# Denominator and numerator of the mixing stage summed in PSUM by TensorE, and a split layer normalization

### Which function is being tuned?

```python
x = layernorm(x + attention(x))                       # gated delta rule, 32 heads
x = layernorm(x + wkv(time_decay, time_first, k=x, v=ctx))
x = layernorm(x + moe(x))

# wkv, in exact arithmetic, per batch row and feature (a running maximum keeps it in range):
#   den_t = sum_{s<t} exp(-(t-1-s)*exp(time_decay)) * exp(k_s)       + exp(time_first + k_t)
#   num_t = sum_{s<t} exp(-(t-1-s)*exp(time_decay)) * exp(k_s) * v_s + exp(time_first + k_t) * v_t
#   y_t   = num_t / den_t

# moe: routing, then 32 experts of width 96 and 16 of width 128
logits = x @ gate_w.T
rw = softmax(logits); sel = top_k(sigmoid(logits), 4)
w = rw[sel] / rw[sel].sum()
a = silu(x @ Wg) * (x @ Wu) * w       # per expert
out = a @ Wd                          # large + 0.05 * small
```

### What does the change do?

- The term exp(time_first + k) is computed by ScalarE with time_first as a bias (ekf). GpSimd multiplies ek and ekf by the values (ekv, ekvf).
- TensorE opens two PSUM banks with a matmul; VectorE's scans overwrite them; TensorE then adds ekf and ekvf on top by matmuls with the identity. Reciprocal and product go by feature tile, and so do the matmuls that transpose the result back.
- A layer normalization now centers x first, and multiplies by the inverse deviation in an instruction of its own. After the second one only the centered x is transposed; the inverse deviation is applied later: in ScalarE's Exp and Silu as a scale, in the routing weights, in the limits of the scores, and by a scaled identity for the residual.
- The logits come after the first of the three terms of the first gate tile. The routing has fewer steps.
- GpSimd computes the second power ahead of the splits of up 1. Fewer keep_clock calls are made.

The declarations of tiles and semaphores are left out.

```diff
@@ -1103,23 +1103,16 @@
     def weigh(self, act, f):
 
         act.wait_ge(self.clamped, 1)
-        f(self.first[:], self.u, ACT.Exp).then_inc(self.first_set, 1)
-
-
-LN_STEPS = 5
-
-
-def layer_norm(v, dve, acc, x, stats, mv, rstd, ln, done, meanwhile=None):
+
+
+def layer_norm(v, dve, acc, x, stats, mv, rstd, ln, done, centered):
 
     v.bn_stats(stats[:], x).then_inc(ln, 1)
     dve.wait_ge(ln, done + 1)
     v.bn_aggr(mv[:], stats[:]).then_inc(ln, 1)
     dve.wait_ge(ln, done + 2)
     v.tensor_scalar(rstd[:], mv[:, 1:2], LN_EPS, None, ALU.add).then_inc(ln, 1)
-    if meanwhile:
-        meanwhile()
-    dve.wait_ge(ln, done + 4)
-    v.tensor_scalar(acc[:], x, mv[:, 0:1], rstd[:], ALU.subtract, ALU.mult).then_inc(ln, 1)
+    v.tensor_scalar(acc[:], x, mv[:, 0:1], None, ALU.subtract).then_inc(centered, 1)
 
 
 def layer_norm_power(pool, rstd, powers, ln, done):
@@ -1127,13 +1120,19 @@
     pool.tensor_tensor(rstd[:], rstd[:], powers[:, BG * HG:BG * HG + 1], ALU.pow).then_inc(ln, 1)
 
 
+def layer_norm_scale(v, dve, acc, rstd, ln, done, centered, n):
+    dve.wait_ge(centered, n)
+    dve.wait_ge(ln, done + 4)
+    v.tensor_scalar(acc[:], acc[:], rstd[:], None, ALU.mult).then_inc(ln, 1)
+
+
 TERMS = ((0, 0), (0, 1), (1, 0))
 NSPLIT = 8
 
 SPLITS = [x for x in MOE_ORDER if x[0] != "down"]
 EARLY_HI = (2, 3, 6)
 EARLY = 6
-WARM_START, WARM_MIX, WARM_NORM, WARM_TOKENS = 5, 12, 5, 1
+WARM_START, WARM_MIX, WARM_NORM = 5, (2, 1, 3), 3
 
 
 POOL_SPLITS = {("gate", 1), ("up", 1), ("gate", 2), ("up", 2)}
...
@@ -1257,25 +1264,35 @@
             last = tr(kbank[:, k * S:k * S + S], acc[:, k * P:k * P + P], ident)
         last.then_inc(k_tr, 1)
         mm(dbank[:, 0:D], ident, acc[:], start=True, stop=False)
-        keep_clock(WARM_MIX)
-        pe.wait_ge(y_step, 1)
+        for bank in (bbank, abank):
+            last = mm(bank[:, 0:KT * R], ident, const[:, 0:KT * R], start=True, stop=False)
+        last.then_inc(added_to, 1)
+        keep_clock(WARM_MIX[0])
+        for n, bank, part, ready, step in ((2, bbank, ekf, ekf_done, den_step), (3, abank, ekvf, ekvf_done, num_step)):
+            pe.wait_ge(ready, 1)
+            pe.wait_ge(scan_done, n)
+            for k in range(KT):
+                last = mm(by_scan(bank)[:, k, 0:S], ident, part[:, k], start=False, stop=(k == KT - 1))
+            last.then_inc(step, 1)
+            keep_clock(WARM_MIX[n - 1])
         for k in range(KT):
+            pe.wait_ge(y_step, k + 1)
             last = mm(dbank[:, k * P:k * P + P], num[:, k, :], ident, start=False, stop=(k == KT - 1))
         last.then_inc(y_tr, 1)
         keep_clock(WARM_NORM)
-        pe.wait_ge(ln, LN2)
+        pe.wait_ge(centered, 2)
         for bank in (hibank, tbank):
             for k in range(KT):
                 last = tr(bank[:, k * S:k * S + S], acc[:, k * P:k * P + P], ident)
             last.then_inc(x_tr, 1)
-        mm(dbank[:, 0:D], ident, acc[:], start=True, stop=False)
-        keep_clock(WARM_TOKENS, ubank[0])
-        pe.wait_ge(x_ev, 1)
-        pe.wait_ge(mix.loaded, 16 * mix.nload)
-        for k in range(KT):
-            last = mm(hbank[1][:, 0:NE], xT[:, k, :], gate[:, k, :], start=(k == 0), stop=(k == KT - 1))
-        last.then_inc(logit_done, 1)
         pe.wait_ge(x_hi, 1)
+
+        def logits():
+            pe.wait_ge(x_ev, 1)
+            pe.wait_ge(mix.loaded, 16 * mix.nload)
+            for k in range(KT):
+                last = mm(hbank[1][:, 0:NE], xT[:, k, :], gate[:, k, :], start=(k == 0), stop=(k == KT - 1))
+            last.then_inc(logit_done, 1)
 
         def inner(kind, c):
 
...
@@ -1286,6 +1303,8 @@
             bank, read = (gbank, sg_done) if kind == "gate" else (ubank, h_done)
             wait_count(pe, read, c - 1)
             for x, y in TERMS:
+                if (kind, c) == ("gate", 0) and y == 1:
+                    logits()
                 if (kind, c) == ("gate", 0) and x == 1:
                     pe.wait_ge(x_lo, 1)
                 for k in range(KT):
@@ -1314,6 +1333,9 @@
             if c < NT:
                 inner("gate", c)
                 inner("up", c)
+            if c == 0:
+                pe.wait_ge(scaling_set, 1)
+                mm(dbank[:, 0:D], scaling[:], acc[:], start=True, stop=False)
             if 1 <= c <= NT:
                 turn(c - 1)
             if c >= AHEAD:
...
@@ -1331,20 +1353,23 @@
         last.then_inc(decay_put, 1)
         act.wait_ge(starts, 1)
         act.wait_ge(k_tr, 1)
-        f(by_half(ubank[0]), by_half(kbank), ACT.Exp).then_inc(ek_done, 1)
         f(ek[:, :, 1:], by_half(kbank), ACT.Exp).then_inc(ek_done, 1)
+        for k in range(KT):
+            last = f(ekf[:, k], kbank[:, k * S:k * S + S], ACT.Exp, bias=mix.u[:, k:k + 1])
+        last.then_inc(ekf_done, 1)
         for kind, i in SPLITS[before:after]:
             split_hi(act, kind, i)
         act.wait_ge(x_tr, 1)
         f(xr[0][:], by_half(hibank), ACT.Copy).then_inc(x_hi, 1)
-        act.wait_ge(route, ROUTE_EXP)
-        f(ex[:], ex[:], ACT.Exp).then_inc(ex_done, 1)
+        act.wait_ge(mx_done, 1)
+        act.wait_ge(ln, LN2)
+        f(ex[:], hbank[1][:, 0:NE], ACT.Exp, bias=mx[:], scale=rstd[:]).then_inc(ex_done, 1)
 
         def silu(c):
             act.wait_ge(ring.used["gate"], c + 1)
             wait_count(act, h_done, c - 1)
             n = tile_width(c)
-            f(sg[:, c % 2, 0:n], gbank[c % 2][:, 0:n], ACT.Silu).then_inc(sg_done, 1)
+            f(sg[:, c % 2, 0:n], gbank[c % 2][:, 0:n], ACT.Silu, scale=rstd[:]).then_inc(sg_done, 1)
 
         def turned(c):
             act.wait_ge(h_tr, c + 1)
...
@@ -1364,39 +1389,37 @@
         v = nc.vector
         flat = lambda x: x[:].rearrange("p k r -> p (k r)")
         dve.wait_ge(ring.used["o"], NG)
-        layer_norm(v, dve, acc, tbank[:, 0:D], stats, mv, rstd, ln, 0,
-                   meanwhile=lambda: split_lo(dve, v, "gate", 0, 0))
+        layer_norm(v, dve, acc, tbank[:, 0:D], stats, mv, rstd, ln, 0, centered)
+        split_lo(dve, v, "gate", 0, 0)
+        layer_norm_scale(v, dve, acc, rstd, ln, 0, centered, 1)
         split_lo(dve, v, "gate", 0, 1)
 
         dve.wait_ge(decay_put, 1)
         v.memset(by_scan(decbank)[:, :, 0:1], 0.0).then_inc(scan_done, 1)
         dve.wait_ge(scan_done, 1)
         dve.wait_ge(starts, 1)
-        dve.wait_ge(ek_done, 2)
+        dve.wait_ge(added_to, 1)
+        dve.wait_ge(ek_done, 1)
         steps = decbank[:, 0:KT * R]
-        dve.wait_ge(mix.loaded, 16 * mix.nload)
-        v.tensor_tensor(ekv[:, :, 1:], by_half(ubank[0]), val[:], ALU.mult).then_inc(ekv_done, 1)
         v.tensor_tensor_scan(bbank[:, 0:KT * R], steps, flat(ek), 0.0, ALU.mult, ALU.add).then_inc(scan_done, 1)
         dve.wait_ge(ekv_done, 1)
         v.tensor_tensor_scan(abank[:, 0:KT * R], steps, flat(ekv), 0.0, ALU.mult, ALU.add).then_inc(scan_done, 1)
-        dve.wait_ge(scan_done, 2)
-        dve.wait_ge(mix.first_set, 1)
+        denbank, numbank = (by_scan(bank)[:, :, 0:S] for bank in (bbank, abank))
+        dve.wait_ge(den_step, 1)
         for k in range(KT):
-            v.scalar_tensor_tensor(den[:, k], ek[:, k, 1:], first[:, k:k + 1], by_scan(bbank)[:, k, 0:S], ALU.mult, ALU.add
-                                   ).then_inc(den_step, 1)
-        dve.wait_ge(scan_done, 3)
-        for k in range(KT):
-            v.scalar_tensor_tensor(num[:, k], ekv[:, k, 1:], first[:, k:k + 1], by_scan(abank)[:, k, 0:S], ALU.mult, ALU.add
-                                   ).then_inc(num_step, 1)
-        dve.wait_ge(den_step, KT)
-        v.reciprocal(den[:], den[:]).then_inc(den_step, 1)
-        dve.wait_ge(den_step, KT + 1)
-        dve.wait_ge(num_step, 2)
-        v.tensor_tensor(num[:], num[:], den[:], ALU.mult).then_inc(y_step, 1)
+            v.reciprocal(den[:, k], denbank[:, k]).then_inc(den_step, 1)
+            dve.wait_ge(den_step, k + 2)
+            dve.wait_ge(num_step, 1)
+            v.tensor_tensor(num[:, k], numbank[:, k], den[:, k], ALU.mult).then_inc(y_step, 1)
         split_lo(dve, v, "up", 0, 0)
         dve.wait_ge(y_tr, 1)
-        layer_norm(v, dve, acc, dbank[:, 0:D], stats, mv, rstd, ln, LN1,
-                   meanwhile=lambda: split_lo(dve, v, "up", 0, 1))
+        layer_norm(v, dve, acc, dbank[:, 0:D], stats, mv, rstd, ln, LN1, centered)
+        split_lo(dve, v, "up", 0, 1)
+        dve.wait_ge(ln, LN2)
+        v.reciprocal(std[:], rstd[:]).then_inc(std_done, 1)
+        dve.wait_ge(std_done, 1)
+        dve.wait_ge(starts, 1)
+        v.tensor_scalar(lims[:], lims[:], std[:], None, ALU.mult).then_inc(std_done, 1)
 
 
         count = [0]
@@ -1407,20 +1430,20 @@
             count[0] += 1
             dve.wait_ge(route, count[0])
 
-        spread = lambda x: x.to_broadcast([P, NE])
         dve.wait_ge(x_tr, 2)
         v.tensor_copy(xT[:], by_half(tbank)).then_inc(x_ev, 1)
         dve.wait_ge(x_hi, 1)
         v.tensor_tensor(xr[1][:], by_half(tbank), xr[0][:], ALU.subtract).then_inc(x_lo, 1)
```

(58 more changed lines are left out.)

### What does the profiler show before the change?

The page is one execution under the profiler, slowest core; times in us unless marked ns, Lnnn a source line. Parts: engine busy times, 40 slices in busy tenths (PEclk is TensorE's granted clock), DMA queues, the critical chain, the costliest instruction groups (busy, mean ns, idle before and its releaser), DMA issues.

```text
span 205.4 us, 5109 instructions; the slowest of 8 cores (200.7 to 205.4 us)
## 1 busy us (share of the span) xinstructions
PE 190.3 (93%) x1950; PEld 165.7 (81%) x1950; DVE 153.2 (75%) x429; ACT 108.6 (53%) x243; POOL 86.9 (42%) x99
## 2 busy tenths in 40 slices
PE   8879999999939959999999999999999999999991
PEld 7779977895728958489988899887797999988880
DVE  0897999988997999874989857138779977882212
ACT  3266393664216544488775543647058758762220
POOL 4129999999609990000793017625540000000001
PEclk9999999999975995599999999999999999999999
DMA  7899994755860332033022020558999999800000
GB/s 176 262 333 319 310 356 144 223 195 165 219 223 3 107 105 102 3 102 105 3 81 81 10 70 3 153 151 227 300 317 354 322 336 341 330 11 0 2 0 26
DMA packets 10535, 33.75 MB, mean 164 GB/s; under 512 B 1168, under 2 KB 1808, under 8 KB 10512
## 3 DMA queue, kind: packets, MB, share of 16 engines
q1 hardware_dynamic: 10512, 33.44, 51.6%
HBM read 33.30 MB, written 0.13 MB: 163 GB/s over the span
## 4 chain that ended last, share of the span: by engine, by line
issue 35%; PE 31%; POOL 23%; DMA 4%; DVE 4%; SPq 1%; ACT 1%; POOLq 0%; DVEq 0%
PE bank L580 7%; POOL tap_prod L989 6%; DMA slabs<-in_weights 4%; PE bank L553 4%; PE bank L561 4%; POOL vv L991 4%; PE bank L438 3%; POOL wr L1230 3%; POOL Lc L1010 3%; POOL kq L991 3%; DVE U L918 2%; PE bank L505 2%; PE bank L568 2%; PE bank L447 2%; PE bank L502 2%
## 5 line engine op out<-in xcount | busy, mean ns | idle before, releaser
L438 PE MATMUL bank<-head,slabs 128*128 128x128 f32 x256 | 32.0, 282 | 2.1 <-DMA slabs<-in_weights 2.1
L438 PEld LDWEIGHTS bank<-head,slabs 128*128 128x128 f32 x256 | 30.7, 196 | 3.8 <-DMA slabs<-in_weights 2.7
L1292 PE MATMUL bank<-wr,xr 128*128 128x384 f32 (+1 forms) x144 | 31.4, 367 | 0.0
L1292 PEld LDWEIGHTS bank<-wr,xr 128*128 128x128 f32 x144 | 25.8, 188 | 2.2
L1127 POOL TENSOR_TENSOR rstd<-rstd,powers 128x1 f32<-128x1 f32 x3 | 2.3, 772 | 53.2 <-DVE rstd L1118 53.2
L1446 DVE SCALAR_TENSOR_TENSOR h<-bank,cw,sg 128x96 f32<-128x96 f32 (+1 forms) x48 | 12.4, 320 | 8.9 <-ACT sg L1347 7.5
L447 PE MATMUL bank<-slabs,head 128*128 128x512 f32 x32 | 16.5, 653 | 0.0
L809 DVE SCALAR_TENSOR_TENSOR vv<-bank,const,vv 128x127 f32<-128x127 f32 (+2 forms) x60 | 15.7, 336 | 0.0
L580 PE MATMUL bank<-slabs,Y 128*128 128x256 f32 x64 | 15.2, 382 | 0.0
L1230 DVE TENSOR_TENSOR wr<-more_slabs,wr 128x768 fp32r<-128x768 f32 (+1 forms) x12 | 12.1, 1041 | 1.8 <-ACT wr L1222 1.8
L1309 PE MATMUL bank<-more_slabs,hT 128*128 128x256 f32 x56 | 13.2, 379 | 0.0
(11 more groups left out here) (192 smaller groups left out, 437.2 us busy)
## 6 DMA issues: line engine op xcount, KB each, us to landing
slabs<-in_weights SPq DMA_DIRECT2D x36, 512.0 KB, 6.1
slabs<-in_weights SPq DMA_DIRECT2D x12, 384.0 KB, 4.1
more_slabs<-in_weights SPq DMA_DIRECT2D x12, 384.0 KB, 10.5
more_slabs<-in_weights SPq DMA_DIRECT2D x8, 512.0 KB, 10.6
head<-in_head SPq DMA_DIRECT2D x1, 248.0 KB, 3.2
const<-in_table SPq DMA_DIRECT2D x1, 227.5 KB, 6.6
late<-in_late SPq DMA_DIRECT2D x1, 176.0 KB, 10.8
acc<-in_x SPq DMA_DIRECT2D x1, 128.0 KB, 10.8
```

Of the source, the lines that this page charges most:

```text
L438: last = mm(out[:, a * S:a * S + S], w[:, k, a * P:a * P + P], xT[:, k, :], start=(k == 0), stop=(k == KT - 1))
L1292: last = mm(bank[c % 2][:, 0:n], xr[x][:, k, :], w[y][:, k, :], start=(k == 0 and x == y), stop=(k == KT - 1 and x == 1))
```

### What were the times without the change?

| | us |
|---|---|
| time, median of 3 runs | 208.52 (207.31 to 209.26) |
| time of the profiled execution | 207.38 |
| its span, slowest core (core 5) | 205.4 |
| spans of the 8 cores | 200.7 to 205.4 |
| TensorE busy | 190.3 (93%) |
| VectorE busy | 153.2 (75%) |
| ScalarE busy | 108.6 (53%) |
| GpSimd busy | 86.9 (42%) |

### What did the forecast say?

One dependent chain from the end of attention to token routing was taken to set the time, with TensorE never idle after it. Gains of 0.7 + 0.9 + 0.2 + 0.2 = 2.0 us took 208.5 to 206.5 us, range 205.2 to 207.8.

### What happened to the run time?

Run time went up by 0.62%.

The changed kernel took 209.64 us (median of 20 runs, 208.03 to 212.02) against 209.00 us for the kernel before (20 runs). The ratio is 1.0062, with a 95% interval of 1.0039 to 1.0084: slower by about 0.6%, where 206.5 us and a gain of 1% were forecast. In a later series, where the kernel before took 207.22 us, the same changed kernel gave 1.0014 (0.9971 to 1.0058). So the size of the loss is uncertain, but a gain of 1% lies outside both intervals.

The account below looks back on a forecast made before the run.

Parts of the forecast that it names:

- The step that failed: Second normalization to first h: 0.9 us gained by earlier centering, about 0.2 us by routing; no term for the later splits.
- The strongest way to a slower end: GpSimd delivers power or split late, TensorE's clock falls: 3 us loss, 209.5 us; slower by over 1% had chance 0.07.
- Mixing stage: Bank-opening matmuls cost nothing; fused multiply-adds go, reciprocal halved by feature tile, half the y matmuls early: 0.7 us gained.
- Second normalization: Centering starts without GpSimd's power: 0.9 us gained; expert matmuls 0.8 us earlier, cancelled by logits and rescaled residual.
- First and last normalizations: Only the scaling is left behind the power: perhaps 0.1 us gained in each.
- Routing: Fewer routing steps and an earlier Exp remove some of TensorE's waits for h: about 0.2 us gained.
- TensorE without idle time afterwards: From 160 to 170 us TensorE is busy 10.00 of 10.00 us, so gains ahead of it should reach the end.

### Why was the prediction wrong?

**The outcome and its main cause.** 206.5 us and a gain of 2.0 us were forecast; the kernel took 209.64 us against 209.00 (ratio 1.0062, 1.0039 to 1.0084). The main cause is that GpSimd's splits of weights were moved into the routing. Three splits of 1.82 us run after the second power, where there were two, and they held two short VectorE instructions on the path, on every core: the cast of the indices (1.53 us instead of 0.17) and the comparison with them (1.90 instead of 0.29), together 2.97 us more than before. TensorE, which had 0.1 us or less to wait for the experts' first product h before, waited 2.46 us for it. With only the split of up 1 put back ahead of the power, the comparison took 0.29 us, the first h came 1.58 us earlier than in the changed kernel, and the kernel was faster than the kernel before (ratio 0.9945, 0.9899 to 0.9991, in a series in which the changed kernel itself was not run). With only that split moved behind the power in the kernel before, that one became slower (1.0094, 1.0050 to 1.0137). The Trainium skill, page "SBUF — State Buffer", section "Who interferes with whom", says that VectorE and GpSimd share a pair of ports under an exclusive lock, that the one that issues second is blocked until the other's instruction is done, that a cast can enter a mode that takes the pair, and that a VectorE instruction with two SBUF inputs contends with a GpSimd instruction that reads SBUF. The comparison has two SBUF inputs; that the cast ran in such a mode is not shown, only that it was held. The trace agrees with the blocking: the cast ended at 152.70 us, when GpSimd's second split ended (149.03 + 2 x 1.82 = 152.67), and a reduction with a single PSUM input, amid the splits, took its 0.18 us.

**The step that failed.** The sum gave the stretch from the second normalization to h a gain, 0.9 us for the normalization and 0.2 for shorter routing, and put the later place of the splits at nothing. The stretch was 1.39 us longer (8.98 against 7.59). The late splits were looked at for one thing only, whether they would keep the power or TensorE waiting; what a running split does to VectorE was not asked. In the kernel before both splits ended at 151.38 us and the cast began at 151.54, so no row there had a held cast in it, but the row of the splits lay right ahead of it. A possible sign was there the other way round: the second power took 0.82 us on GpSimd just behind a VectorE split, and 0.56 us where none ran. Counted from the second statistics, the first routing instruction now comes 1.08 us earlier (3.22 us instead of 4.30), and the splits end 2.32 us later (7.63 instead of 5.31): the gain ahead of the routing and the reordering together put the two on top of each other.

**The strongest way to a slower end.** It was named as GpSimd delivering the power or a split late to others, with TensorE's clock falling, 209.5 us. The time came out close to that, but by luck, for it came another way. The power was quicker (0.56 us instead of 0.82), and the timeline lists no wait of TensorE for a split. The removed warm-up calls did not lower the clock: in the changed kernel's profiles the granted clock was 1.00 on all eight cores from 132 to 152 us. It did fall on some cores, but only after TensorE's 2.46 us wait for h.

**Mixing stage, forecast 0.7 us.** The forecast was that a reciprocal halved by feature tile lets half of the y matmuls go early, and that the bank-opening matmuls cost nothing. The mechanism was right, but the term was too large: the gain was 0.38 us (8.96 us with the old sums in the new kernel, 8.58 with the new). The opening matmuls did end as early as the scan had started, 1.79 us after the scaled acc (142.03 and 140.24), but the scan followed only 0.21 us after their end, which was put at nothing. The two halves of the reciprocal take 0.96 and 0.95 us, more than the 1.75 us of the whole, and wait for TensorE's sum first. From the scan to the last product it took 4.04 us (142.24 to 146.28) instead of 4.40 (137.87 to 142.27), and from there to the statistics 0.58 instead of 0.81: 0.36 + 0.23 - 0.21 = 0.38.

**Second normalization, forecast 0.9 us,** because centering no longer waits for the power. Right, and a little more: the tile that is transposed is ready 1.24 us after the statistics (146.86 to 148.10) instead of 2.33 (146.07 to 148.40). It was also forecast that the expert matmuls start about 0.8 us earlier after this tile, but that the logits and the rescaled residual between them cancel this. Right too: they start 0.96 us after it instead of 1.77, and the first 24 of them end 6.33 us after it (154.43) instead of 6.21 (154.61).

**First and last normalizations, forecast 0.1 us each.** The first gave 0.48 us: scaling takes 0.35 us instead of 0.55, and the power took 0.57 instead of 0.94. The last gave 0.13.

**Routing, forecast 0.2 us,** for fewer steps and an earlier Exp. Without the two holds, routing would have taken 5.73 - 2.97 = 2.76 us from its first instruction to the weights, against 2.96. That is the forecast figure, but this stretch did not bound h before: the weights were ready at 153.33 us and the first Silu at 153.57, and h waited for the Silu. So fewer steps alone would have brought nothing; the earlier Exp is what counts, for Silu now ends 6.19 us after the second statistics (153.05) instead of 7.50. Silu with the scale read from a tile takes 0.58 us instead of 0.49, which was not in the sum. The stretch from h to the third statistics became 0.10 us longer; why is not shown.

**TensorE without idle time afterwards, so gains and losses reach the end.** Right on the cores whose clock did not fall: from 160 to 170 us TensorE was busy for 10.00 us in both kernels. The sum of the stages is -0.86 + 1.39 + 0.10 - 0.13 = +0.50 us, or 0.24%. With the splits nearly clear of the routing, first to third statistics took 62.54 us against 64.22 before; with the 0.1 us of the end this is 1.8 us of the 2.0 that were forecast. That is the trace alone: the ratio of the times, 1.0001 (0.9932 to 1.0070), does not show this gain.

**What stays open.** The measured 0.62% is more than the 0.24% of that sum. In some cores TensorE's clock fell after the wait for h, which made the experts' stretch 0.7 to 1.0 us longer there (one core of eight in the first profile, four in the second). With five warm-up calls in the wait it happened on none of the eight, but the times did not show it (1.0002 against 1.0014, with intervals of about 0.4% to each side). In that series the changed kernel itself was not measurably slower than the kernel before, and 0.24% lies within its interval. How much of the first measurement's excess is the clock, and how much the variation of the attention ahead of it (2.9 to 6.2 us between the cores of one profiled execution), is not settled.

### What carries over to other kernels?

When instructions are reordered on GpSimd, look at what VectorE does in the same microseconds and not only at who waits for GpSimd's results: a split of 1.8 us in the background made a cast of 8 values per partition take 1.53 us, and no wait was listed for it. A VectorE row far above the usual time of its form, amid a long GpSimd row, is the sign. Long GpSimd instructions belong where VectorE idles or has no instruction of the kind that was held; those with a PSUM input were not (a reduction took 0.18 us amid the splits, a subtraction of 256 columns 0.42). GpSimd had 3.14 us of idle time ahead of the power. The changed kernel left them unused and was 0.6% slower than the kernel before; with one split put there it was 0.5% faster, in another series.

### What did the runs show of the hardware that was not expected?

- Which instruction is held is decided by less than the timeline resolves. In the kernel before with one split moved behind the power, the subtraction started 3.53 us after the first split on one core (150.48 and 146.95) and took 0.19 us, and the cast behind it was held for 1.70. On another core the distance was the same 3.53 us (147.85 and 144.32), and the subtraction was held for 1.91 us and the cast not at all. Both started just ahead of the second split's end, which came 3.59 to 3.62 us after the first split's start (two thirds of 5.39 and 5.43 us).
- The power of a 128x1 tile on GpSimd took 0.94 and 0.82 us where a VectorE split with two SBUF inputs had started just ahead of it (137.51 and 146.84, the power at 137.55 and 146.99), and 0.55 to 0.57 us where none had. The hold seems to go both ways. No run took only that split away.
- After the same wait of 2.44 to 2.48 us for h, TensorE's granted clock fell on some cores and not on others: on one and on four of eight in the two profiles of the changed kernel, and on two of eight with the old sums put back. After a wait of 1.82 us it fell on both cores that had one. At core 0 of the changed kernel's second profile it was 0.59 and 0.55 in the stretches from 153 to 157 us, which is a mix of the upper (2.4 GHz) and the lower level (1.2 GHz), and 12 expert matmuls took 3.25 us; at core 1 they took 2.36. With warm-up matmuls in the wait it stayed at 1.00 on all eight cores.
